# Key rotary rows written once per column of heads, and eight key loads for four

### What does this kernel compute?

```
Kc = (c_kv @ W_UK).reshape(B, S, N_HEADS, D_H).transpose(0, 2, 1, 3)
Kr = rope((x @ W_KR)[:, None, :, :])
Kr = jnp.broadcast_to(Kr, (B, N_HEADS, S, D_HR))
...
Q = jnp.concatenate([Qc, Qr], axis=-1)
K = jnp.concatenate([Kc, Kr], axis=-1)
scores = jnp.einsum('bhqd,bhkd->bhqk', Q, K)
```

### Which lines change?

The DRAM tensor `kdram` keeps only the 8 content rows, and a new tensor `krope` holds the 16 key rotary rows with one copy per column j (4 copies in place of 16). The two rotary writes so carry 32 KB each in place of 128 KB. Each row group's load of 24 rows (96 KB) becomes two: 8 content rows of its own (32 KB) and the 16 rotary rows (64 KB), which all four row groups read from the same DRAM rows. The waits that count loads are raised to eight a batch.

```diff
-    kdram = nc.dram_tensor("kdram", [2, ROWS, RG, NQ, S], fp32).ap()
+    kdram = nc.dram_tensor("kdram", [2, DH, RG, NQ, S], fp32).ap()
+    krope = nc.dram_tensor("krope", [2, 4 * DR, NQ, S], fp32).ap()
...
             def keys_out(f):
                 need(sp, s["cont_ready"], f + 1)
-                need(sp, stk_in[par(f)], half(f) * (DMA * RG))
+                need(sp, stk_in[par(f)], half(f) * (DMA * 2 * RG))
                 sp.dma_start(section(kdram, f, 0, DH), cont[:, par(f), 1, :]).then_inc(s["k_out"], DMA)
                 need(sp, s["rope_ready"], f + 1)
                 for c in range(2):
-                    rows = kdram[par(f)][DH + 2 * DR * c:DH + 2 * DR * (c + 1)].rearrange("r i j n -> r (i j) n")
+                    rows = krope[par(f)][2 * DR * c:2 * DR * (c + 1)]
                     src = rope[H * DR + DR * c:H * DR + DR * c + 2 * DR, par(f), c:c + 1, :]
-                    sp.dma_start(rows, src.to_broadcast([2 * DR, H, S])).then_inc(s["k_out"], DMA)
+                    sp.dma_start(rows, src.to_broadcast([2 * DR, NQ, S])).then_inc(s["k_out"], DMA)
...
+            def keys_in(v):
+                need(sp, s["k_out"], 3 * DMA * (v + 1))
+                need(sp, s["sc_done"], NQ * v - NQ)
+                for i in range(RG):
+                    sp.dma_start(stk[GROUP * i:GROUP * i + DH, par(v), :, :], kdram[par(v)][:, i])\
+                      .then_inc(stk_in[par(v)], DMA)
+                    sp.dma_start(stk[GROUP * i + DH:GROUP * i + ROWS, par(v), :, :], krope[par(v)])\
+                      .then_inc(stk_in[par(v)], DMA)
...
                 if vproj:
-                    stack(kdram, stk, stk_in, "k_out", v)
+                    keys_in(v)
                     stack(qdram, stq, stq_in, "q_out", v)
...
-                    need(pe, stk_in[par(a)], (half(a) + 1) * (DMA * RG))
+                    need(pe, stk_in[par(a)], (half(a) + 1) * (DMA * 2 * RG))
```

### Where does the old version spend its time?

One profiled execution on the slowest core, in us unless ns is written; L12 is line 12 of the kernel. 1 busy time (PEld: TensorE's weight loads), 2 busy tenths in 40 slices (PEclk: granted clock), 3 DMA queues, 4 the chain that ended last, 5 costly groups with the idle time before them and its releaser, 6 DMA issues.

```text
span 429.1 us, 12082 instructions
## 1 busy us (share of the span) xinstructions
PE 364.4 (85%) x3951; PEld 296.8 (69%) x3951; DVE 300.9 (70%) x1017; ACT 267.9 (62%) x464; POOL 226.8 (53%) x301
## 2 busy tenths in 40 slices
PE   3615889999798999898899899999999999999162
PEld 1413567767465676665666699999999999999120
DVE  2422799999688899887978877875555555555157
ACT  2323778988687898886756876666666666664000
POOL 2110324677577688677565767777744444444200
PEclk9965999999899899999959999999999999999668
DMA  8955655667677766656661322234342222210297
GB/s 272 339 110 131 152 146 147 159 163 172 161 190 195 204 176 165 153 135 164 170 176 34 70 75 71 76 93 111 99 137 84 60 60 58 60 46 32 88 289 217
DMA packets 56462, 58.36 MB, mean 136 GB/s; under 512 B 7216, under 2 KB 50225, under 8 KB 56273
## 3 DMA queue, kind: packets, MB, share of 16 engines
q1 hardware_dynamic: 52080, 49.10, 44.5%
q0 software_dynamic: 4320, 8.50, 5.7%
HBM read 33.76 MB, written 24.26 MB: 135 GB/s over the span
## 4 chain that ended last, share of the span: by engine, by line
PE 41%; POOL 26%; issue 15%; DMA 8%; DVE 6%; SPq 2%; ACT 1%; POOLq 0%; DVEq 0%
PE SC L653 22%; POOL queue L1423 13%; PE OB L665 11%; POOL rstd L1400 3%; PE FA L569 2%; PE SC L483 2%; DMA kdram<-rope 2%; POOL rstd L1375 2%; DMA pt<-ydram 1%; POOL ve L1395 1%; POOL pl L1388 1%; POOL root L1403 1%; DMA wm<-wmod 1%; DVE pt L1331 1%; POOL wog L1381 1%
## 5 line engine op out<-in xcount | busy, mean ns | idle before, releaser
L729 ACT ACTIVATE pt<-SC 128x1536 f32<-128x1536 f32 x64 | 92.9, 1451 | 39.8 <-PE SC L483 39.8
L653 PE MATMUL SC<-xTs,wgu 128*128 128x128 f32 x852 | 107.2, 276 | 0.6 <-issue 0.6
L653 PEld LDWEIGHTS SC<-xTs,wgu 128*128 128x128 f32 x852 | 100.8, 192 | 0.9 <-issue 0.9
L1458 POOL DMA_INDIRECT ydram<-ysb,xb x71 | 69.4, 978 | 59.8 <-DVE ysb L1236 48.5
L957 DVE SCALAR_TENSOR_TENSOR pt<-pt,cst 128x1024 f32<-128x1024 f32 x64 | 78.2, 1222 | 17.1 <-ACT pt L729 17.0
L1423 POOL DMA_INDIRECT queue<-pl,dest x64 | 76.2, 1190 | 24.7 <-POOL pl L1413 12.4
L483 PE MATMUL SC<-stq,stk 24*128 24x256 f32 (+1 forms) x1024 | 64.0, 367 | 29.1 <-DMA stq<-qdram 24.8
L483 PEld LDWEIGHTS SC<-stq,stk 24*128 24x128 f32 x1024 | 49.1, 196 | 44.6 <-DMA stq<-qdram 28.1
L798 ACT ACTIVATE sg<-SC 128x384 f32<-128x384 f32 x71 | 34.8, 490 | 53.5 <-PE SC L653 53.3
L790 ACT ACTIVATE wgu<-gu,ws 128x704 f32 x71 | 62.6, 882 | 0.5 <-issue 0.4
L505 PE MATMUL OB<-pt,va 128*32 128x256 f32 (+1 forms) x1024 | 59.3, 352 | 2.6 <-DVE pt L959 2.6
(11 more groups left out here) (167 smaller groups left out, 517.2 us busy)
## 6 DMA issues: line engine op xcount, KB each, us to landing
stk<-kdram SPq DMA_DIRECT2D x64, 96.0 KB
stq<-qdram SPq DMA_DIRECT2D x64, 96.0 KB
xb<-queue SPq DMA_DIRECT2D x71, 65.5 KB, 1.8
kdram<-rope SPq DMA_DIRECT2D x32, 128.0 KB
qdram<-rope SPq DMA_DIRECT2D x32, 128.0 KB
pt<-ydram SPq DMA_DIRECT2D x16, 256.0 KB, 4.9
bc<-modrow SPq DMA_DIRECT2D x16, 192.0 KB
gu<-gup SPq DMA_DIRECT2D x1, 2816.0 KB, 12.1
```

The costliest lines, as they stand in the source:

```text
L653: last = mm(GUB[b % 2][:, n, c * P:(c + 1) * P], wgu[:, b % 2, n, c * P:(c + 1) * P], xTs[:, b % DEEP, :], start=True, stop=True)
L729: af(pt[:, j, :, 0:S + P], SC[:, :, 0:S + P], ACT.Exp, scale=SCALE).then_inc(s["exp_done"], 1)
L1458: G.indirect_dma_start(ydram, bass.IndirectOffsetOnAxis(xb[:, slot(b), D + 1:D + 2].bitcast(u32), 0), ysb[:, slot(b), :], None, bounds_che ...
```

### How long did it take before?

| what | value |
|---|---|
| median of three runs | 431.17 us |
| profiled execution, its own time | 430.95 us |
| its span in the trace | 429.1 us |
| TensorE matmuls busy | 364.4 us, 85% of the span |
| VectorE (DVE) busy | 300.9 us, 70% |
| ScalarE (ACT) busy | 267.9 us, 62% |
| GpSimd (POOL) busy | 226.8 us, 53% |
| mean granted TensorE clock | 0.936 of full speed |
| hardware DMA queue | 52,080 packets, 49.10 MB, 44.5% of 16 engines' span |

### What was predicted before the run?

The prediction took SP's queue to bound the attention stage. Ten steps (-14.3), the fifteenth step (-3.0) and the start (-2.8) sum to -20.1 us, from 430.95 to 411 us, range 404 to 427.

### Did it help?

Faster: a run takes 4.3% less time than it did.

The changed kernel took **412.86 us** (median of four runs, 410.93 to 413.98) beside 430.65 us for the kernel before (with a fourth run of it): a ratio of 0.957, 95% interval 0.950 to 0.965. Measured a second time, with six runs, the ratio was 0.957 again (0.952 to 0.961). The profiled execution took 410.93 us for a span of 409.1, 20.0 us less than the one before.

What follows compares the result with a forecast made beforehand.

Steps and rivals of the forecast that it cites:

- the forecast's own part of it: Whole kernel: the prediction's main case, all its terms as forecast, 404 to 418 us, chance 0.68.
- SP paced the stage: Attention stage: SP's queue, back to back for 12.89 us a step, sets PE's step of 12.98 us.
- Rotary writes, -0.7 us of issue: SP's step: the two smaller rotary writes issue in 0.8 us the pair for 1.49, saving 0.7 us.
- Pressure, -3.3 us with a quarter left: SP's step: 4.45 us held behind the rotary writes goes with bytes, so a quarter stays, saving 3.3 us.
- Loads, +1.9 us: SP's step: four more key loads cost 1.9 us of SP, less if small ones issue quicker.
- Steps of 11.55 us: Ten steps, fifth to fifteenth batch: VectorE and PE become the limit at 11.55 us a step, saving 14.3 us.
- The fifteenth step, -3.0: Fifteenth batch's step: without PE's wait the upper clock holds, 13 us for 15.97, saving 3.0 us.
- The start, -2.8: Before the first scores: rotary writes land 2.5 us after issue, loads start 4.4 us sooner, saving 2.8 us.
- GpSimd at no cost: Attention stage: GpSimd's 18.2 us of waits for `bc` shrink, off the path, since it only follows.
- Rival D: SP's step: issue count decides, the step grows to 14.8 us at most, kernel slower at 451 us; chance 0.08.
- B: Attention stage: pressure only halves, SP still paces at 12.2 us a step, 420 us (418 to 427); chance 0.18.
- C: Attention stage: gain and price cancel, SP's step stays at 12.5 to 13.1 us, 427 to 435 us; chance 0.06.

Runs made afterwards that it cites:

- e2: Kernel before with its four loads, but from the third batch on the rotary writes carry only a quarter of the copies (32 KB each): 415.26 us, ratio 0.964.
- e9: Changed kernel with one unused 1 KB column between the rotary rows in DRAM, so written rows are not contiguous: 410.70 us, ratio 0.955 to the kernel before.
- e3: Changed kernel with eight loads, but 8 copies of the key rotary rows written (64 KB a write): 413.77 us, ratio 0.963 to the kernel before.
- e5: Changed kernel without VectorE's clamp of the 128 off-diagonal score columns (four instructions a step): 411.24 us, ratio 0.955 to the kernel before.
- e10: Changed kernel with all four query loads of the fifteenth batch held until the fourteenth's scores are done: 416.23 us, 0.967 times the kernel before.
- e6: Changed kernel with 12 key loads a batch, each 64 KB rotary load cut into two of 32 KB: 413.94 us, ratio 0.958 to the kernel before.
- e7: Changed kernel with 20 key loads a batch, each rotary load cut into four of 16 KB: 441.01 us, ratio 1.023 to the kernel before.
- e4: Kernel before, all copies and four loads, with the two key rotary writes issued after the query writes: 451.33 us, ratio 1.050.
- e8: Changed kernel with only the fifteenth batch's last query load held until the fourteenth's scores are done: 413.01 us, ratio 0.960 to the kernel before.

### Why was the prediction right?

The time, 411 us forecast and 412.86 measured, lies inside the range (404 to 427) and inside the forecast's own part of it (404 to 418), and the mechanism is the one named. By its steps:

- **SP paced the stage: right.** The four corners of the change show it. Sixteen copies with four loads: 12.98 us a step; with eight: 14.69. A quarter of the copies with four loads: 11.54; with eight: 11.53. Fewer bytes make the gain; loads cost only where SP is the pace.
- **Rotary writes, -0.7 us of issue: wrong.** They stayed at 0.722 us. The duration goes with the form of the destination (0.302 in e2 and e9), not with the bytes. Nothing hung on it but a part of the start, 0.8 us by e9's first scores (31.49 us for 32.32).
- **Pressure, -3.3 us with a quarter left: mis-sized.** By the medians (2.266 - 0.387) + (2.694 - 0.426) = 4.15 us went, nearly all of it. e3 shows that the proportion was wrong: half the bytes already free four fifths. Why, no run shows.
- **Loads, +1.9 us: too much.** Smaller loads are mostly issued in 0.30 to 0.33 us, and the step's eight took 2.93 us, 1.0 more. With the two terms before, SP's own step came to 9.4 us for 10.8. As SP no longer paced, none of the three errors reached the time of a step.
- **Steps of 11.55 us: 11.53 measured.** But "late next is VectorE, and PE beside it" was too sure of VectorE: PE is busy 114.28 of 115.28 us, and e5 took 1.2 us a step from VectorE and gained nothing: POOL, close behind already and 0.5 us a step busier in that run, paced it.
- **The fifteenth step, -3.0: -4.44 measured.** The clock held its upper level, and e10 brings the 15.9 us back with a stand of PE. What I had not seen is the other side: 1.98 us were given back behind it. VectorE, with the first table of expert blocks to make in the same steps, is late in the sixteenth step (the 1.52 us at 211.33). The traces tie this to the shorter fifteenth step: with 11.53 us for it PE waits and the sixteenth batch's scores take 10.01 us, with 15.90 us in e10 there is no such wait and they take 8.13, as before.
- **The start, -2.8: -3.37**, with the landing at 2.54 us for the 2.5 taken.
- **GpSimd at no cost: right**, as PE's steps give the time and its 18.2 us of waits for `bc` are gone; but that it "only follows" holds by a small margin, since e5 makes it the pace.
- **Rival D's rule**, from the Trainium skill's page "DMA: Bandwidth & Descriptors" (section "Rules for kernel authors"), to join small transfers, did not decide: e6 cuts the loads finer still at no cost to the steps. e7 shows where it does begin to.

Of the rivals, B and C are excluded by the steps (11.53 us, with SP idle for 21.9 us in 14 waits), D by `bc` at 0.387 us. The nearness of the sum (20.1 forecast, 20.0 in the profiled execution) is partly luck: the fifteenth step and the part given back were off by 1.4 and 2.0 us in opposite directions, and the profiled execution of the changed kernel is the shortest of its four. By the medians the gain is 17.8 us.

### What carries over to other kernels?

When an issue of the same shape takes 0.35 us in one place and 2.7 in another, look at what stands ahead of it in the queue: here the long one was held, and its cost belonged to the transfer in front. Moving that transfer behind the others does not remove its cost: in e4 the wait for it to land was dearer than the held issues. A queue that runs back to back for as long as a step lasts is the step's pace, however idle its engine looks in a table of busy shares; then count its issues *and* what holds them. And before splitting or joining transfers, see whether the queue has slack, since here the same four issues cost 1.7 us a step with the queue full (14.69 for 12.98) and nothing with it free.

### What was not expected of the hardware?

- Two writes of 32 KB from the same rows took 0.722 us each to issue to a contiguous destination, and 0.302 us to rows with a gap between them or 16 KB apart.
- The held time does not go with bytes: 4.3 us a step with 16 copies, 0.9 with 8, 0.1 with 4.
- With 1.2 us a step taken off VectorE, GpSimd's busy time over ten steps was 99.9 us for 94.9, with the same instructions. In the changed kernel's second trace and in e2, e3, e6, e8 and e9 it is 94.7 to 95.1 us. Why it grows, no run shows.
- After a stand of 1.52 us at the same place PE kept its upper clock in one trace of the changed kernel and lost it in the other; after 2.14 us it was granted 0.50, and the step took 15.9 us in place of 11.5.
